# A pipelined attention, RNN, LSTM and expert kernel: iterations written out, low part of the recurrence shared between two engines, unread products late in each iteration

## What was changed

The loop over iterations 2 to 4 is written out. In slots 17 to 31 of the iterations that have both attention and experts (1 to 5), two or three products of 512 fp16 columns are put at the end of the slot's experts; nobody reads what they write. The low part r_lo is computed on VectorE in slots 0 to 3, 12 to 22 and 31, and in all slots of iterations without attention, and on GpSimd elsewhere. The experts of slot 0 go ahead of the key projection. The RNN's input products go to the end of the slot before. The second expert layers of the last two iterations beside the LSTM are dealt one per slot over 20 slots, in place of two or three per slot over eight.

```diff
+def rest_on_vector(do_lstm, do_attn, s):
+    return do_lstm and (not do_attn or s < 4 or 12 <= s < 23 or s == STEPS - 1)
...
+BUSY = {17: 2, 18: 3, 19: 3, 20: 3, 21: 3, 22: 3, 23: 3, 24: 3, 25: 2, 26: 3, 27: 3, 28: 2, 29: 2, 30: 2, 31: 2}
+LAST_BUSY_IN_Q = 19
...
+BESIDE_LAST = Experts([(layer, n) for layer in (W1, W2) for n in range(NET)], [2] * 10 + [1] * 20 + [0] * 2)
...
 def experts_of(i):
-    return ALONE if isinstance(i, int) and i == NCHUNK else BESIDE_LSTM
+    if isinstance(i, int) and i >= NCHUNK - 2:
+        return ALONE if i == NCHUNK else BESIDE_LAST
+    return BESIDE_LSTM
...
-            with eng.Fori(2, NCHUNK - 3) as i:
+            for i in range(2, NCHUNK - 2):
                 iteration(i, True, True, True, True)
-            iteration(NCHUNK - 3, True, True, True, True)
...
+            def keep_busy(c, s, n):
+                queries = s <= LAST_BUSY_IN_Q
+                pe.wait_ge(y_ready, NET * c + (NET - 1 if queries else NET))
+                for k in range(n):
+                    pe.matmul((q_bank if queries else y_bank)[:, :], wl_parts[:, 0, 0:P], wl_parts[:, 0, :], start=True, stop=True,
+                              skip_group_check=True)
...
                     if do_lstm:
                         lstm(i, s)
                     r = rec_step(i, s) if do_rec else None
-                    k = block_of(i, XWR_SLOTS, s) if do_rec else None
-                    if k is not None:
...
-                        rec_input(k, k_half(k, XWR_SLOTS, s))
                     if r is not None:
                         recurrence(r, s)
+                    if do_experts and s == 0:
+                        for layer, n, hb in experts.units(s):
+                            hidden(i - 1, n, hb)
...
                     if do_experts:
-                        for layer, n, hb in experts.units(s):
+                        for layer, n, hb in experts.units(s) if s else []:
                             (hidden if layer is W1 else expert_out)(i - 1, n, hb)
...
+                        if do_attn and s in BUSY:
+                            keep_busy(i - 1, s, BUSY[s])
                     if do_rec:
+                        k = block_of(i, XWR_SLOTS, s + 1)
+                        if k is not None:
...
+                            rec_input(k, k_half(k, XWR_SLOTS, s + 1))
...
# GpSimd
-                    if r is not None:
+                    if r is not None and not rest_on_vector(do_lstm, do_attn, s):
                         pool.wait_ge(r_full_ready, r + 1)
...
# VectorE
                     if do_lstm:
                         lstm(i, s)
+                        r = rec_step(i, s)
+                        if r is not None and rest_on_vector(do_lstm, do_attn, s):
+                            dve.wait_ge(r_full_ready, r + 1)
+                            ring = ring_of(r, s)
+                            dve.tensor_tensor(r_lo[:], r_full[:, ring, :], r_hi[:], ALU.subtract).then_inc(r_lo_ready, 1)
```

More of the change, by code:

```diff
@@ L641, in iteration @@
                     r = rec_step(i, s) if do_rec else None
-                    k = block_of(i, XWR_SLOTS, s) if do_rec else None
-                    if k is not None:
-                        if isinstance(k, int) and k == 0:
-                            pe.wait_ge(rec_weights, 1)
-                        rec_input(k, k_half(k, XWR_SLOTS, s))
                     if r is not None:
                         recurrence(r, s)
+                    if do_experts and s == 0:
+                        for layer, n, hb in experts.units(s):
+                            hidden(i - 1, n, hb)
                     if do_attn:
@@ L675, in iteration @@
                             gate_logits()
+                        if do_attn and s in BUSY:
+                            keep_busy(i - 1, s, BUSY[s])
                     if do_rec:
+                        k = block_of(i, XWR_SLOTS, s + 1)
+                        if k is not None:
+                            if isinstance(k, int) and k == 0:
+                                pe.wait_ge(rec_weights, 1)
+                            rec_input(k, k_half(k, XWR_SLOTS, s + 1))
                         for gate in range(4):
@@ L786, in iteration @@
                         for layer, n, hb in experts.units(s):
-                            if layer is W1:
+                            if layer is W1 and do_attn and s == 0:
+                                pass
+                            elif layer is W1:
                                 hidden(i - 1, n, hb)
@@ L867, in iteration @@
                     if do_experts:
-                        if s == BASE_SLOT and experts is BESIDE_LSTM:
+                        if s == BASE_SLOT and experts is not ALONE:
                             add_base(i - 1)
```

## The computation

```python
x = x + _L0_cond_ref(x, cond, ...)   # 16 heads; each token attends to cond and to its 3 neighbours
x = x + _L1_cond_ref(x, cond, ...)   # h = tanh(x_t @ Wx + b + h @ Wh), 256 steps
x = x + _L2_cond_ref(x, cond, ...)   # LSTM, 256 steps
x = x + _L3_cond_ref(x, cond, ...)   # 4 experts (2 chosen per sequence) and a shared one, 128 -> 512 -> 128

# in _L2_cond_ref
def step(carry, xw_t):
    prev_h, prev_c = carry
    a = xw_t + prev_h @ Wh
    i, f, o = (sigmoid(a[:, n * H:(n + 1) * H]) for n in range(3))
    g = jnp.tanh(a[:, 3 * H:])
    next_c = f * prev_c + i * g
    next_h = o * jnp.tanh(next_c)
    return ((next_h, next_c), next_h)
```

## The kernel as it stood

| what | before |
|---|---|
| median of three runs | 557.98 us |
| the profiled execution, its span | 557.26 us, 555.5 us |
| mean granted TensorE clock | 0.669 |
| busy: TensorE, VectorE, ScalarE, GpSimd | 439.2, 311.4, 225.2, 187.8 us |
| 285 to 288 us (thin slots): TensorE busy, clock | 1.43 of 3 us, 0.50 |
| 312 to 315 us (after the turn): TensorE busy, clock | 2.77 of 3 us, 1.00 |
| key projection L481, two instructions, at 306.55 and at 314.67 us | 0.82 and 0.50 us |
| bias product L557, 256 columns, at 300.09 us | next product starts 0.22 us later |
| r_lo L853 on GpSimd | 203 ns |
| cell L1088 on VectorE | 0.17 to 0.21 us |
| residual x0 (L1069) of iterations 3 and 4 starts at | 249.66 and 305.94 us |

### One profiled run, no edit

The page is one execution under the profiler, slowest core; times in us unless marked ns, Lnnn a source line. Parts: engine busy times, 40 slices in busy tenths (PEclk is TensorE's granted clock), DMA queues, the critical chain, the costliest instruction groups (busy, mean ns, idle before and its releaser), DMA issues.

```text
span 555.5 us, 16534 instructions
## 1 busy us (share of the span) xinstructions
PE 439.2 (79%) x5723; PEld 381.5 (69%) x5723; DVE 311.4 (56%) x1733; ACT 225.2 (41%) x1319; POOL 187.8 (34%) x499
## 2 busy tenths in 40 slices
PE   5738689859995999599959996899689955995392
PEld 5437378658884888488848884888578954894282
DVE  2876136466646664666466656665574444444427
ACT  1302214322753275326532653265426432642242
POOL 0606664416351634263416351625162111100000
PEclk9857555555896589657975896579755565556557
DMA  7710000000000000000000000000000000000001
GB/s 228 217 32 0 2 2 2 1 4 2 1 4 1 2 4 3 2 2 0 0 0 0 0 0 0 0 3 2 1 3 2 1 2 2 2 2 2 0 1 38
DMA packets 8136, 7.90 MB, mean 14 GB/s; under 512 B 1831, under 2 KB 6572, under 8 KB 8076
## 3 DMA queue, kind: packets, MB, share of 16 engines
q1 hardware_dynamic: 8076, 7.13, 4.3%
HBM read 6.61 MB, written 0.52 MB: 13 GB/s over the span
## 4 chain that ended last, share of the span: by engine, by line
PE 51%; DVE 23%; ACT 11%; issue 8%; POOL 6%; DMA 1%; POOLq 0%; SPq 0%; DVEq 0%; ACTq 0%
PE gates_bank L575 9%; PE gates_bank L579 5%; DVE cell L1088 5%; PE h_bank L606 5%; DVE cell_prod L1085 4%; ACT cell_bank L773 4%; ACT cell L760 4%; DVE h_hi L1092 4%; PE q_bank L620 3%; PE k_bank L543 3%; PE k_bank L481 3%; PE y_bank L606 3%; PE y_bank L620 3%; PE k_bank L503 3%; PE gates_bank L559 2%
## 5 line engine op out<-in xcount | busy, mean ns | idle before, releaser
L575 PE MATMUL gates_bank<-h_hi,wl_parts 128*128 128x4 f16 x2040 | 94.2, 168 | 67.9 <-DVE h_hi L1092 65.3
L575 PEld LDWEIGHTS gates_bank<-h_hi,wl_parts 128*128 128x128 f16 x2040 | 82.0, 105 | 95.1 <-DVE h_hi L1092 92.4
L853 POOL TENSOR_TENSOR r_lo<-r_full,r_hi 128x4 f16<-128x4 f32 x256 | 51.9, 203 | 238.7 <-ACT r_full L749 235.9
L1085 DVE SCALAR_TENSOR_TENSOR cell_prod<-cell 128x8 f32<-128x8 f32 x256 | 44.1, 172 | 107.1 <-ACT cell L760 102.0
L760 ACT ACTIVATE cell<-gates_bank 128x16 f32<-128x16 f32 x256 | 47.3, 185 | 137.5 <-PE gates_bank L579 130.4
L773 ACT ACTIVATE cell_bank<-cell 128x4 f32<-128x4 f32 x256 | 45.4, 177 | 82.2 <-DVE cell L1088 82.1
L1092 DVE SCALAR_TENSOR_TENSOR h_hi<-cell,cell_bank 128x4 f16<-128x4 f32 x256 | 40.4, 158 | 64.4 <-ACT cell_bank L773 64.4
L804 POOL TENSOR_TENSOR prod<-q_s,kd_s 128x384 f32<-128x384 f32 x64 | 64.2, 1006 | 26.6 <-ACT q_s L701 14.1
L579 PE MATMUL gates_bank<-h_lo,wl_parts 128*128 128x4 f16 x1020 | 65.6, 169 | 0.0
L748 ACT ACTIVATE r_hi<-rec_bank 128x4 f16<-128x4 f32 x256 | 44.6, 174 | 26.1 <-PE rec_bank L594 23.2
L1088 DVE SCALAR_TENSOR_TENSOR cell<-cell_prod 128x4 f32<-128x4 f32 x256 | 47.5, 186 | 8.7
(11 more groups left out here) (199 smaller groups left out, 877.1 us busy)
## 6 DMA issues: line engine op xcount, KB each, us to landing
fw_s<-in_fw SPq DMA_DIRECT2D x10, 256.0 KB
x_in<-in_xT SPq DMA_DIRECT2D x1, 512.0 KB, 3.6
wk_s<-in_wk SPq DMA_DIRECT2D x1, 512.0 KB, 4.4
wv_s<-in_wv SPq DMA_DIRECT2D x1, 512.0 KB, 5.9
wq_s<-in_wq SPq DMA_DIRECT2D x1, 512.0 KB, 5.9
wo_s<-in_wo SPq DMA_DIRECT2D x1, 512.0 KB, 6.2
out_y<-acc SPq DMA_DIRECT2D x1, 448.0 KB, 3.3
spread_f<-in_spread SPq DMA_DIRECT2D x6, 64.0 KB, 3.9
```

Source lines behind the costliest of these rows:

```text
L575: pe.matmul(gates_ps[half][:, gate, col, :], wl_parts[:, part, gate * P:(gate + 1) * P], h_hi[:], start=False, stop=False, skip_group_chec ...
L853: pool.tensor_tensor(r_lo[:], r_full[:, ring, :], r_hi[:], ALU.subtract).then_inc(r_lo_ready, 1)
L1085: dve.scalar_tensor_tensor(cell_prod[:], cell[:, 0:2, :], 1.0, cell[:, 3:5, :], ALU.add, ALU.mult).then_inc(cell_prod_ready, 1)
```

## A guess before measuring

The LSTM chain was taken to set the pace where TensorE has little else to do, TensorE itself at the turns. Gains of 10, 5 less 3, 5 less 1, 3 and 0 summed to 19 us: 539 us, range 529 to 553.

## Timing with the edit

Run time went down by 3.2%.

The changed kernel takes 540.61 us, median of four runs (540.26 to 540.87), against 558.51 us before (557.19 to 559.08): a ratio of 0.9682, 95% interval 0.9662 to 0.9703. The forecast was 539 us, 529 to 553. Of the 19 executions of the kernel before that ran beside four of the experiments, one took 688.34 us, at a granted clock of 1.00; it is left out of the ratios, and its cause is not known.

A forecast was written before the change was run, and what follows sets the result against it.

The forecast's parts named there:

- The clock would hold, and thin slots would not get longer: Iterations 1 to 5: clock stays up over the turn; three unread products, about 0.65 us at full clock, fit in thin slots.
- 10 us from four turns: Slots 0 to 2 go from about 7.1 us to 5.0, experts fill about 0.5: 2.6 us in each of four turns.
- Experts ahead of the key projection: Slot 0 at the turns: these experts fill about 0.5 us of a wait, part of 2.6 us a turn.
- 2 us net in the late slots: Late in five iterations: faster projections and inputs give 1 us each, 5 in all; unread products take back 3.
- 4 us net from moving r_lo: Cell L1088 spared 0.04 us of overlap in some 16 slots of five iterations and 42 later: 5 us, less 1 for VectorE.
- 3 us from the flat deal: Last two iterations: seven slots of 1.8 us in each get 0.2 to 0.3 us shorter, 3 us.
- Nothing from the written-out loop: The loop over iterations 2 to 4, written out, does the same work: 0 us.
- The way to a slower kernel: Unread products fail to hold the clock: 0.3 us in 15 slots of five iterations, 22 us; about 572 us; slower 0.10.

## Looking back

### Why the forecast was right in the total, and where its terms were off

The main cause of the gain is the unread products, through TensorE's clock, which they hold at full speed over the thin slots and into the dense start of the next iteration. Without them the changed kernel takes 547.2 us and not 540.6; put alone into the kernel before, they take it from 557.9 to 550.7 us. They are thus worth 6.6 to 7.2 of the 17.9 us. The flat deal alone took the kernel before from 557.6 to 553.7 us, and written-out iterations alone to 554.7 us. From the first h_hi to the last, which is the LSTM's chain of 256 steps, the three alone add up to 7.45 + 4.55 + 3.52 = 15.5 of 16.56 us. That sum is partly chance: the unread products alone took 6.5 us off the four turns and the written-out iterations alone 2.3, more than the 7.2 us that the turns lost in all.

- **The clock would hold, and thin slots would not get longer: right.** In the changed kernel the granted clock is 1.00, the full 2.4 GHz, from slot 3 of iteration 1 to slot 2 of iteration 6, where it fell to 0.50 in each iteration before. The Trainium skill, "TensorE: Matmul & The Clock Gate", section "Part 1: The HAM clock gate", says that the default state is throttled and activity releases the throttle; the clock lines with and without the unread products agree, though the last part below has stretches in which activity did not raise or hold the clock. Three of 512 columns left TensorE 0.33 us idle ahead of the next step, and the clock itself is worth next to nothing in a thin slot: 1.60 us at full clock, 1.61 at half.
- **10 us from four turns (the first three slots of iterations 2 to 5, where TensorE itself is the limit): the gain was there, but was mis-sized.** These slots came down to 5.04 us (20.15 / 4), as forecast at 5.0. But they took 6.83 us before (27.34 / 4; single turns 6.38 to 7.25), not 7.1, so four turns gave 7.2 us. Of this 4.7 us (24.85 - 20.15) goes when the unread products are taken out of the changed kernel. Experts ahead of the key projection were to bring 0.5 us a turn; with them put back a turn was 0.13 us longer, and the kernel took 539.7 us, so in its time they bring nothing that can be measured.
- **2 us net in the late slots (5 us from faster TensorE work, less 3 for the unread products): right in size, made up otherwise.** Slots 17 to 31 went from 126.74 to 124.01 us over five iterations. Only 1.0 us of that (125.05 - 124.01) is what the unread products bring net of their cost; they make slot 27 longer by 0.25 us (1.89 against 1.64). Written-out iterations alone gave 0.7 us there. That leaves about 1 us. In the kernel before, once in each of the five iterations, the cell operation ran beside a large GpSimd addition and took 0.30 to 0.37 us (in slot 26 in iterations 2 to 4), and in the changed kernel it never takes more than 0.19. That these moved apart because the RNN's input products moved is likely, but no run has that edit alone, so it is not shown.
- **4 us net from moving r_lo, the low part of the RNN's state, off GpSimd: too high.** The cell operation, the LSTM's update on VectorE, did get shorter (186 ns to 169), but with r_lo back on GpSimd the time from first to last h_hi grew by only 0.59 us in the profiled execution, the fastest of four; the median grew by 2.7 us, and the runs don't settle how much of that is the kernel. The step looked at thin slots. Where VectorE has more to do (slots 3, 17 and 18) the move gave 0.04 to 0.09 us back in each, and in slot 30 it gave back 0.14 us, because GpSimd, freed of r_lo, began a large addition just ahead of an LSTM operation.
- **3 us from the flat deal: too low.** It gave 3.9 us by the medians and 4.55 us from first to last h_hi. A slot with three expert units took 2.18 us, not the 1.8 us that was taken for all seven, and with one unit 1.64 us.
- **Nothing from the written-out loop: this term failed.** Alone it gave 2.8 us (interval of the ratio 0.9903 to 0.9973). The forecast took the same work to mean the same time, and missed that slot 10 took 2.09 us in the loop and 1.82 outside, and that iterations differ in when the clock returns. In its profiled execution slots 9 and 10 gave 1.1 us and the turns 2.3, and 1.1 us of these lies in iteration 5, which was never in the loop; iteration 1, which was not in it either, lost 1.6 us. The ten executions run from 551.5 to 557.1 us.
- **The way to a slower kernel, a clock that does not hold, was seen once in a profile.** In one execution of the changed kernel with the experts of slot 0 behind the key projection the clock fell in slots 22 to 24 of iteration 5, and these took 2.02, 2.01 and 2.51 us instead of 1.62. That run took 545.6 us where the median of the same kernel was 539.7; the fall itself is 1.7 us of this.

So the total of 539 us came out right because errors cancelled, which is luck: 10 us for the turns and 4 for the low parts were too much (7.2, and 0.6 to 2.7), and 2 for the late slots, 3 for the deal and 0 for the loop too little (2.7, 4.4 and, in slots 9 and 10, 11.48 - 10.29 = 1.2). The turns, the late slots, the deal and slots 9 and 10 make up 7.2 + 2.7 + 4.4 + 1.2 = 15.5 of the 16.56 us.

### What to carry to other kernels

Where a latency chain leaves TensorE idle and a dense stretch follows, the time to save lies in the dense stretch: filler products in the idle time can have it start at full clock. They cost little as long as they fit in the gap at full clock; behind a product that waits for another engine they did not fit, and cost 0.25 us. Price filler at half clock too, because when the clock falls it delays the very chain that it stands beside. Before giving each part of a compound change a price, take the interval from one step of the chain to the next for every slot, over all iterations; the turns here ran from 6.38 to 7.25 us. And when an operation leaves an engine, look at what that engine now does earlier, and beside what.

### What the runs showed of the hardware

- Filler is no guarantee of the clock. With two or three products of 512 columns in each slot and TensorE busy for 2.19 and 2.52 of 3 us, the granted clock fell to 0.50 (1.2 GHz) in one execution.
- A busy TensorE is not enough for the clock either: in iteration 6 of the kernel before it was 0.50 at 420 to 440 us, with TensorE shown busy for all 20 us; most of its instructions there were products of 4 columns and fp32 expert products:

```profile
420.00:430.00 10.00, 10.00 (x118) 8.44 (x118) 4.64 (x33) 7.00 (x38) 1.21 (x6) 0.50 0.01 2
430.00:440.00 10.00, 10.00 (x119) 9.12 (x120) 4.23 (x28) 5.59 (x31) 1.49 (x7) 0.50 0.01 2
```

- A GpSimd operation that started first held back the LSTM's small operations on VectorE (4 and 8 columns) until it ended. In the changed kernel the cell operation takes 0.16 to 0.17 us where no GpSimd operation runs beside it, and 0.18 to 0.19 us where r_lo (0.20 us on GpSimd) began 0.02 to 0.03 us before it. Beside GpSimd's addition of 128x128, which began 0.15 us before and lasted 0.45 us, cell_prod took 0.33 us and not 0.17. Wherever such a GpSimd operation outlasted the usual time of these two, they ended 0.00 to 0.03 us after it, 86 times in this trace. The Trainium skill, "SBUF — State Buffer", section "SBUF: two separate sides", says that VectorE and GpSimd share a pair of ports as an exclusive lock: the one that starts first has it for the whole instruction and the other fully blocks, and that this takes in a VectorE operation with two SBUF inputs beside a GpSimd operation that reads SBUF. The trace agrees: the cell operation loses little to r_lo because the two start almost together and are almost equally long.
- The moment at which the clock returns moved by some microseconds between kernels whose work ahead of it differed little. Slots 1 to 3 of iteration 1 took 4.89 us before, where the clock was 1.00 from 144 us on, and 6.59 us in the changed kernel, where it was still 0.50 at 144 to 146 us:

```profile
144.00:146.00 2.00, 2.00 (x23) 1.94 (x23) 0.95 (x7) 1.40 (x7) 0.00 (x0) 0.50 0.00 0
146.00:148.00 2.00, 2.00 (x24) 1.99 (x24) 1.22 (x8) 1.27 (x8) 0.00 (x0) 0.69 0.03 8
```

These are rows of the changed kernel, which lost 1.0 us in slots 0 to 3 there (9.47 us against 8.52).
